# A second residual row, the inverse of x1 ahead of the mask, splits cut into quarters, and the projection ahead of the turn of queries and keys

## The chip, the cores and the metric

The kernel runs on one core of one Trainium2 chip. It is one launch in float32 (fp32r for the large products). The metric is the device time of the launch in microseconds (us), the median of several runs.

## The reference, cut to what matters

4096 tokens of 256 features go through a causal linear attention with 16 heads, a layer norm, a mixture of 8 experts (the best 2 for each token) with one shared expert, and a second layer norm.

```python
def _kernel(x, gamma, beta):                       # features of queries and of keys
    xn = (x - x.mean(-1)) / (jnp.std(x, ddof=1) + 1e-06)
    return jnp.square(gamma * xn + beta)
qkv = x @ Wqkv + bqkv
q, k, v = jnp.split(qkv, 3, axis=2)
kerq, kerk = _kernel(q, ...), _kernel(k, ...)      # then 16 heads of 16
kv  = jnp.cumsum(jnp.einsum('bhtf,bhtg->bhtfg', kerk, vh), axis=2)
out = jnp.einsum('bhtf,bhtfg->bhtg', kerq, kv)
Z   = 1.0 / (jnp.einsum('bhtf,bhtf->bht', kerq, jnp.cumsum(kerk, axis=2)) + 1e-06)
x   = layernorm(x + (out * Z) @ Wo + bo)           # "x1"
# feed-forward: the shared expert for all rows, 2 of 8 experts for each row
g, u = x @ wg.T, x @ wu.T ; y = (silu(g) * u) @ wd.T
x   = layernorm(x + shared + routed)
```

## The kernel before, in words

The tokens are 32 tiles of 128 rows. The first third of the run is the attention loop: 32 steps, written out in Python, one for each tile. Each engine has its own instruction stream, whose order is the order of the calls in that engine's function `step`, and the streams meet in semaphores. Work of different tiles overlaps in one step: with `now` the tile n, `last` is n-1, `before_last` n-2, `after` n+1, `second` n+2, `third` n+3.

What each engine does in step n:

- **PE** (TensorE, `step` above L840): scores of `now` (L686), values of `after` (L648), the turn of the inverse denominators of `last` (`turn_inverses`, L737), queries and keys of `second` (`qk`, L648), the turn of queries and keys of `after` (`turn_qk`, L673), the output projection of `last` (`project`, L746), attention of `now` (`attend`, L705, L710), denominators (L717), and the state's sums (L728).
- **DVE** (VectorE): denominator and its inverse for `last` (L1340, L1346), the state (L1361), the causal mask of `now` in two halves (`mask`, L1322) with `attn_out` of `last` between them (L1354), the statistics of `second` (L1297, L1303), with `x1_inverse` (L1387) and `x1_shift` (L1391) of `before_last` between their parts, the residual of `last` (`residual`, L1372), the inverse and shift for `second` (L1308 to L1314), and two running sums of keys of `after` (`key_sums`, L1333) around the layer norm's statistics of `last` (L1378, L1383).
- **ACT** (ScalarE): spread inverses (L1019), copies (L1008, L981), the high part of x (L1071), key rows (`key_rows`, L998), logits and x1 of `before_last` (`make_logits` L1025, `make_x1` L1030), the features of keys and then of queries of `after` (L991), with the standard deviation of `second` (L961) between them, the normalisation of `second` (L969), the bias (L974), and the standard deviation of x1 of `last` (L1013).
- **POOL** (GpSimd): key rows before squaring (`affine_keys`, L497, L499), x plus bias (L518, L519), the low part of x (L490), the queries spread over pairs of heads (`pair_queries`, L506), the products for the denominators (`products`, L535).

The row before the layer norm stands in one buffer `res` of 264 columns. `residual` of tile n-1 writes it and waits until ACT has read the row of tile n-2 in `make_logits` and `make_x1`. These wait for `x1_inverse` and `x1_shift`, which stand behind the second half of the mask on DVE.

A product in fp32r takes each operand as a high and a low part. Three operands of the shared expert, of 128 x 1024 each (gate, up, down), are split in the attention loop: ACT writes the high part in one instruction at the end of steps 11, 13 and 23 (`split_shared_hi`, L1062, L1065), and POOL the low part at the end of steps 12, 14 and 24 (`split_shared_lo`, L524, L528). The same splits for the 8 experts' gates and ups are made in the shared feed-forward stage behind the loop, where DVE writes the low part (`split_lo`, L1289).

Behind the loop stand the shared expert for 26 tiles, 71 tiles of routed rows with the weights of one expert each, and the last 6 tiles of the shared expert; the change touches there only `split_lo`.

Of the kernel before, what the change touches and what calls it, by code (L numbers as in the profile page):

```python
# [5 lines left out]
ALU = mybir.AluOpType  # L6
ACT = mybir.ActivationFunctionType
AX_X = mybir.AxisListType.X
F32 = mybir.dt.float32
# [30 lines left out]
def post_ln_block(nc, xT, x, wqkv, bqkv, gb_cols, bv_cols, gk_row, bk_row, wo, bo, router, router_bias, ffn_w,  # L40
# [31 lines left out]
    with ExitStack() as ctx:  # L72
# [66 lines left out]
        with ExitStack() as place:  # L139
# [42 lines left out]
            res = at("res", [C + E])  # L182
# [73 lines left out]
        def x1_row(t):  # L256
# [7 lines left out]
        names = """down_hi_done down_lo_done hT_lo_done w_hi_done w_lo_done x_hi_done x_lo_done consts_set masks_set tables_set wqkv_loaded bqkv_loaded params_loaded gu_loaded zero_set zero_filled down_loaded hi_done lo_done  # L264
# [8 lines left out]
        (down_hi_done, down_lo_done, hT_lo_done, w_hi_done, w_lo_done, x_hi_done, x_lo_done, consts_set,  # L273
         masks_set, tables_set, wqkv_loaded, bqkv_loaded, params_loaded, gu_loaded, zero_set, zero_filled,
         down_loaded, hi_done, lo_done, bank_set, half_hi_done, bias_put, bv_spread, bv_mm, bv_eps_set,
# [54 lines left out]
        split_step = (12, 14, 24)  # L330
# [113 lines left out]
        def _(pool):  # L444
# [76 lines left out]
            def split_shared_lo(which):  # L521
                if which < 2:
                    pool.wait_ge(hi_done, which + 1)
                    pool.tensor_tensor(shared_lo[:, which, :], shared_raw[:, which, :], shared_hi[:, which, :].bitcast(F32),  # L524
                                       ALU.subtract).then_inc(lo_done, 1)
                else:
                    pool.wait_ge(down_hi_done, 1)
                    pool.tensor_tensor(down_lo[:, :], down_raw[:, :], down_hi[:, :].bitcast(F32),  # L528
                                       ALU.subtract).then_inc(down_lo_done, 1)
# [111 lines left out]
        def _(pe):  # L641
# [164 lines left out]
            def step(near):  # L806
# [149 lines left out]
        def _(act):  # L956
# [65 lines left out]
            def make_logits(t):  # L1022
                i = t.index
                act.wait_ge(ln_inv_done, i + 1)
                act.activation(logits[:, i, :], res[:, C:], ACT.Copy, scale=ln_inv[:, :]).then_inc(logit_done, 1)  # L1025

            def make_x1(t):
                i = t.index
                act.wait_ge(ln_shift_done, i + 1)
                act.activation(x1_row(t)[:, 0:C], res[:, 0:C], ACT.Identity, scale=ln_inv[:, :],  # L1030
                               bias=ln_shift[:, i:i + 1]).then_inc(x1_done, 1)
# [27 lines left out]
            def split_shared_hi(which):  # L1059
                if which < 2:  # L1060
                    act.wait_ge(gu_loaded, 16)
                    act.activation(shared_hi[:, which, :], shared_raw[:, which, :], ACT.Copy).then_inc(hi_done, 1)  # L1062
                else:
                    act.wait_ge(down_loaded, 16 * (E + 1))
                    act.activation(down_hi[:, :], down_raw[:, :], ACT.Copy).then_inc(down_hi_done, 1)  # L1065
# [7 lines left out]
            def step(near):  # L1073
# [211 lines left out]
        def _(dve):  # L1285
            def split_lo(j):
                which, e = CHUNKS[j]
                dve.wait_ge(hi_done, j + 3)
                dve.tensor_tensor(expert_words(which, LOW, e), raw_words(which, e), expert_words(which, HIGH, e).bitcast(F32),  # L1289
                                  ALU.subtract).then_inc(lo_done, 1)  # L1290
# [73 lines left out]
            def residual(t):  # L1364
# [5 lines left out]
                wait(dve, x1_done, i)  # L1370
                wait(dve, logit_done, i)
                dve.tensor_tensor(res[:, :], wo_ps, xb_sb[:, b, :], ALU.add).then_inc(res_done, 1)  # L1372

            def x1_stats(t):
# [3 lines left out]
                dve.bn_stats(ln_stats[:, :], res[:, 0:C]).then_inc(ln_stats_done, 1)  # L1378
# [33 lines left out]
            def step(near):  # L1412
                now, after, second = near(0), near(1), near(2)
                last, before_last = near(-1), near(-2)
                if last:
# [3 lines left out]
                    add_state(last, 1)  # L1419
                mask(now, 0)  # L1420
# [369 lines left out]
```

## Time and profile before

| | |
|---|---|
| median of 3 runs | 835.18 us (833.53 to 835.19) |
| profiled execution, its own time | 838.73 us |
| span of the profiled execution | 837.0 us |
| granted TensorE clock, mean | 0.978 |
| PE busy | 779.0 us, 93% |
| PE weight loads (PEld) | 635.8 us, 76% |
| DVE busy | 597.3 us, 71% |
| ACT busy | 476.4 us, 57% |
| POOL busy | 406.7 us, 49% |

All times of the trace count from the first instruction of the span; the runs' time also holds what lies around the span (838.73 against 837.0 us here). The span is read in stages: the start and the first three steps of the attention loop up to about 47 us, the loop's steps 3 to 31 up to about 290 us, then the feed-forward stages. A step of the attention loop is counted from one group of score matmuls (L686) on PE to the next. Matmuls are pipelined, so the time that one took on PE is read from its start to the start of the next rather than from its duration.

### The profile page before, as it was taken

To read this page: it belongs to the slowest core of one execution; us is meant where nothing else is said; L and a number is where in the kernel's file an instruction comes from. 1 tells how busy PE (TensorE), PEld (TensorE's weight loads), DVE (VectorE), ACT (ScalarE), POOL (GpSimd) and SP (SyncE) were. 2 spreads that over 40 slices of the span, in tenths; PEclk is the share of its full clock that TensorE was granted. 3 is DMA by queue.
4 is the path that set the end of the run, shared out by engine and by line. 5 is a ranking of instruction groups with operands and counts; after the bars stand their busy time and mean duration, and the time that the engine had idled before them with its cause. 6 is when DMAs were issued, how large, how long until landed. Compare 5 with 4: busy or idle time off the path is not lost.

```text
span 837.0 us, 20966 instructions
## 1 busy us (share of the span) xinstructions
PE 779.0 (93%) x6510; PEld 635.8 (76%) x6510; DVE 597.3 (71%) x1482; ACT 476.4 (57%) x1023; POOL 406.7 (49%) x583
## 2 busy tenths in 40 slices
PE   7899998999999998999979999999999999999981
PEld 6666666666666677888868888888888888888870
DVE  5688888788888877766547676666676667766665
ACT  5567676676757463554425655565555655555534
POOL 6546566665665303788714444444444444443305
PEclk9899999999999999999989999999999999999997
DMA  4544321212210113775513333333333323333365
GB/s 127 183 186 177 121 78 56 61 51 68 75 40 20 53 48 103 230 222 191 173 64 72 62 53 52 53 62 53 51 52 57 58 44 60 53 51 52 70 208 201
DMA packets 54870, 77.25 MB, mean 92 GB/s; under 512 B 6784, under 2 KB 47872, under 8 KB 53632
## 3 DMA queue, kind: packets, MB, share of 16 engines
q1 hardware_dynamic: 35296, 45.37, 17.0%
q0 software_dynamic: 13296, 17.87, 12.7%
q10 hardware_dynamic: 6192, 12.85, 5.3%
q8 instruction: 56, 0.92, 0.4%
q14 instruction: 30, 0.25, 0.1%
HBM read 39.41 MB, written 36.66 MB: 91 GB/s over the span
## 4 chain that ended last, share of the span: by engine, by line
PE 40%; POOL 24%; issue 18%; DMA 7%; DVE 5%; ACT 4%; POOLq 0%; ACTq 0%; SPq 0%; DVEq 0%
PE psum L796 19%; PE psum L890 11%; POOL slot_rows L577 9%; DMA in_sb<-slot_rows 4%; PE psum L871 3%; POOL q_pair L506 3%; POOL prod L535 2%; POOL k_affine L497 2%; PE psum L781 2%; POOL xT_lo L490 2%; POOL xb_sb L519 2%; POOL sum_rows L614 2%; PE psum L648 1%; POOL k_affine L499 1%; DVE f_stats L1700 1%
## 5 line engine op out<-in xcount | busy, mean ns | idle before, releaser
L1604 DVE TENSOR_TENSOR down_lo<-down_sb,down_hi 128x1024 fp32r<-128x1024 f32 x71 | 87.0, 1226 | 85.3 <-ACT down_hi L1184 85.3
L890 PE MATMUL psum<-down_hi,hT_hi 128*128 128x256 f32 x412 | 125.6, 305 | 3.0 <-DVE hT_lo L1403 3.0
L614 POOL DMA_INDIRECT sum_rows<-y_sb,back_index x71 | 111.8, 1574 | 23.0 <-issue 23.0
L1184 ACT ACTIVATE down_hi<-down_sb 128x1024 fp32r x71 | 75.2, 1059 | 75.1 <-PE psum L890 75.1
L890 PE MATMUL psum<-down_hi,hT_lo 128*128 128x256 f32 x412 | 115.5, 280 | 0.0
L890 PE MATMUL psum<-down_lo,hT_hi 128*128 128x256 f32 x412 | 115.3, 280 | 0.0
L570 POOL TENSOR_TENSOR turn<-ones 128x1 f32<-128x1 f32 x71 | 22.9, 323 | 182.0 <-ACT y_sb L1194 167.3
L1050 ACT ACTIVATE in_hi<-psum 128x256 fp32r<-128x256 f32 x103 | 39.6, 384 | 110.9 <-PE psum L781 110.9
L1410 DVE TENSOR_TENSOR h_sb<-psum,h_sb 128x512 f32<-128x512 f32 x103 | 71.1, 691 | 24.3 <-PE psum L796 16.4
L796 PE MATMUL psum<-up_all,in_hi 128*128 x284 | 88.0, 391 | 0.0
L1403 DVE TENSOR_TENSOR hT_lo<-psum,hT_hi 128x512 fp32r<-128x512 f32 x103 | 70.7, 686 | 21.5 <-ACT hT_hi L1173 21.4
L890 PEld LDWEIGHTS psum<-down_hi,hT_hi 128*128 128x128 f32 x412 | 78.1, 190 | 5.6 <-DVE hT_lo L1403 4.2
L1173 ACT ACTIVATE hT_hi<-psum 128x512 fp32r<-128x512 f32 x103 | 60.4, 586 | 36.9 <-PE psum L871 36.9
L890 PEld LDWEIGHTS psum<-down_lo,hT_hi 128*128 128x128 f32 x412 | 78.3, 190 | 0.0
L1322 DVE TENSOR_TENSOR scores<-psum,causal 128x1024 f32<-128x1024 f32 x64 | 77.7, 1216 | 0.7 <-PE psum L686 0.4
L890 PEld LDWEIGHTS psum<-down_hi,hT_lo 128*128 128x128 f32 x412 | 78.1, 190 | 0.0
L1057 ACT ACTIVATE h_sb<-psum 128x512 f32<-128x512 f32 x103 | 61.8, 600 | 25.1 <-PE psum L796 17.8
L506 POOL TENSOR_TENSOR q_pair<-kerT,head_of_pair 128x256 f32<-128x256 f32 x64 | 38.0, 616 | 73.9 <-ACT kerT L991 73.9
L577 POOL DMA_INDIRECT slot_rows<-x_all,position_i x52 | 62.8, 1208 | 16.1 <-issue 15.3
L871 PE MATMUL psum<-ident,h_sb 128*128 128x128 f32 x412 | 62.6, 275 | 6.2 <-DVE h_sb L1410 6.2
L796 PE MATMUL psum<-gate_hi,in_hi 128*128 x142 | 62.6, 441 | 0.0
L796 PEld LDWEIGHTS psum<-up_all,in_hi 128*128 128x128 f32 x284 | 53.4, 188 | 11.7
(214 smaller groups left out, 2035.9 us busy)
## 6 DMA issues: line engine op xcount, KB each, us to landing
slot_rows<-zero_rows SPq DMA_DIRECT2D x8, 1174.5 KB, 5.5
in_sb<-slot_rows SPq DMA_DIRECT2D x71, 130.5 KB, 2.6
xT_sb<-xT SPq DMA_DIRECT2D x32, 128.0 KB, 3.6
x_sb<-x SPq DMA_DIRECT2D x32, 128.0 KB, 2.3
down_sb<-ffn_w SPq DMA_DIRECT2D x8, 512.0 KB, 4.1
gate_raw<-ffn_w ACTq DMA_DIRECT2D x8, 512.0 KB, 4.2
up_raw<-ffn_w ACTq DMA_DIRECT2D x8, 512.0 KB, 4.1
own_sb<-sum_rows SPq DMA_DIRECT2D x16, 256.0 KB, 5.6
```

Of the source, the lines that this page charges most:

```text
L506: pool.tensor_tensor(q_pair[:, b, a, :, :], kerT[:, b, a, :].unsqueeze(1).broadcast_to([P, 2, P]), head_of_pair[:, :].unsqueeze(2).broadca ...
L577: pool.indirect_dma_start(out=slot_rows, in_=x1_row(Tile(0, n)), in_offset=None, out_offset=bass.IndirectOffsetOnAxis(ap=position_i[:, k, ...
L614: pool.indirect_dma_start(out=sum_rows, in_=y_sb[:, b, :], in_offset=None, out_offset=bass.IndirectOffsetOnAxis(ap=back_index[:, m % 4:m % ...
L796: mm = pe.matmul(dst, x_part[:, b, a, :], w[:, words], start=a == 0 and n == 0, stop=a == halves - 1 and n == 2)
L871: mm = pe.transpose(hT_ps[:, m, :], h_sb[:, m * P:(m + 1) * P], ident[:, :])
L890: mm = pe.matmul(y_ps(i, t.parity == 0), h_part[:, m, :], w[:, m * C:(m + 1) * C], start=m == 0 and n == 0, stop=m == inner - 1 and n == l ...
L1057: act.activation(h_sb[:, :], src, ACT.Silu).then_inc(silu_done, 1)
L1184: act.activation(down_hi[:, :], words_of_expert, ACT.Copy).then_inc(part_hi_done, 1)
L1322: dve.tensor_tensor(scores[:, b, n * hpg:(n + 1) * hpg, :], score_ps[:, n * 2:n * 2 + 2, :].rearrange("p j (h t) -> p (j h) t", t=P), caus ...
L1403: dve.tensor_tensor(hT_lo[:, :, :], hT_ps, hT_hi[:, :, :].bitcast(F32), ALU.subtract).then_inc(hT_lo_done, 1)
L1410: dve.tensor_tensor(h_sb[:, :], src, h_sb[:, :], ALU.mult).then_inc(h_done, 1)
L1604: dve.tensor_tensor(down_lo[:, :], words_of_expert, down_hi[:, :].bitcast(F32), ALU.subtract).then_inc(part_lo_done, 1)
```

## The change

Four edits. (1) `res` gets two rows, one for even and one for odd tiles, and `residual` waits for the x1 and logits of one tile earlier. (2) DVE's `x1_inverse` and `x1_shift` of `before_last` move from between and behind the statistics to a place ahead of the mask. (3) The splits of the shared expert are cut into four pieces of 256 columns: ACT makes one in each of steps 9 to 12, 13 to 16 and 23 to 26, behind the high part of x and ahead of the key rows; POOL makes one at the end of each of steps 10 to 13, 14 to 17 and 24 to 27; `split_lo` on DVE issues four instructions of 256 columns one behind the other instead of one of 1024. (4) On PE `project(last)` moves ahead of `turn_qk(after)`.

```diff
-            res = at("res", [C + E])
+            res = at("res", [2, C + E])
...
-        split_step = (12, 14, 24)
+        split_step = (10, 14, 24)
+        QUARTERS = CHUNK // C
...
-            def split_shared_lo(which):
+            def split_shared_lo(which, q):
+                part = slice(q * C, (q + 1) * C)
+                pool.wait_ge(quarter_done, which * QUARTERS + q + 1)
                 if which < 2:
-                    pool.wait_ge(hi_done, which + 1)
-                    pool.tensor_tensor(shared_lo[:, which, :], shared_raw[:, which, :], shared_hi[:, which, :].bitcast(F32),
-                                       ALU.subtract).then_inc(lo_done, 1)
+                    lo = pool.tensor_tensor(shared_lo[:, which, part], shared_raw[:, which, part],
+                                            shared_hi[:, which, part].bitcast(F32), ALU.subtract)
+                    if q == QUARTERS - 1:
+                        lo.then_inc(lo_done, 1)
...
                 for which in range(3):
-                    if now.index == split_step[which]:
-                        split_shared_lo(which)
+                    if 0 <= now.index - split_step[which] < QUARTERS:
+                        split_shared_lo(which, now.index - split_step[which])
...
                 if second:
                     qk(second)
+                if last:
+                    project(last)
                 if after:
                     turn_qk(after)
-                if last:
-                    project(last)
...
-                act.activation(logits[:, i, :], res[:, C:], ACT.Copy, scale=ln_inv[:, :]).then_inc(logit_done, 1)
+                act.activation(logits[:, i, :], res[:, t.parity, C:], ACT.Copy, scale=ln_inv[:, :]).then_inc(logit_done, 1)
...
-                    act.activation(shared_hi[:, which, :], shared_raw[:, which, :], ACT.Copy).then_inc(hi_done, 1)
+                    act.activation(shared_hi[:, which, part], shared_raw[:, which, part], ACT.Copy).then_inc(quarter_done, 1)
...
                 if third:
                     split_x_hi(third)
+                for which in range(3):
+                    if 0 <= now.index - split_step[which] + 1 < QUARTERS:
+                        split_shared_hi(which, now.index - split_step[which] + 1)
                 if second:
                     key_rows(after)
...
                     x1_std(last)
-                for which in range(3):
-                    if now.index == split_step[which] - 1:
-                        split_shared_hi(which)
...
-                dve.wait_ge(hi_done, j + 3)
-                dve.tensor_tensor(expert_words(which, LOW, e), raw_words(which, e), expert_words(which, HIGH, e).bitcast(F32),
-                                  ALU.subtract).then_inc(lo_done, 1)
+                dve.wait_ge(hi_done, j + 1)
+                for q in range(QUARTERS):
+                    part = slice(q * C, (q + 1) * C)
+                    lo = dve.tensor_tensor(expert_words(which, LOW, e)[:, part], raw_words(which, e)[:, part],
+                                           expert_words(which, HIGH, e).bitcast(F32)[:, part], ALU.subtract)
+                lo.then_inc(lo_done, 1)
...
-                wait(dve, x1_done, i)
-                wait(dve, logit_done, i)
-                dve.tensor_tensor(res[:, :], wo_ps, xb_sb[:, b, :], ALU.add).then_inc(res_done, 1)
+                wait(dve, x1_done, i - 1)
+                wait(dve, logit_done, i - 1)
+                dve.tensor_tensor(res[:, b, :], wo_ps, xb_sb[:, b, :], ALU.add).then_inc(res_done, 1)
...
                     add_state(last, 1)
+                if before_last:
+                    x1_inverse(before_last)
+                    x1_shift(before_last)
                 mask(now, 0)
                 if last:
                     attn_out(last)
                 mask(now, 1)
                 if second:
                     qk_stats(second)
-                if before_last:
-                    x1_inverse(before_last)
-                if second:
                     qk_moments(second)
-                if before_last:
-                    x1_shift(before_last)
                 if last:
                     residual(last)
```

What moves on DVE is seen in one step of the loop. Before, from the inverse denominators (`inv_den`) to the residual (`res`); `ln_inv` is x1's inverse, and `routing<-ln_moments,ln_inv` is x1's shift:

```order
L1361 SCALAR_TENSOR_TENSOR state<-psum,head_of_pair,state 128x2x16
L1346 RECIPROCAL inv_den<-den 128x16
L1361 SCALAR_TENSOR_TENSOR state<-psum,head_of_pair,state 128x2x16
L1322 TENSOR_TENSOR scores<-psum,causal 128x1024
L1354 SCALAR_TENSOR_TENSOR attnT<-num_sb,bv_eps,psum 128x128 x2
L1322 TENSOR_TENSOR scores<-psum,causal 128x1024
L1297 BN_STATS stats<-psum 128x6 x2
L1387 RECIPROCAL ln_inv<-ln_std 128x1
L1303 BN_AGGR moments<-stats 128x2 x2
L1391 SCALAR_TENSOR_TENSOR routing<-ln_moments,ln_inv 128x1
L1372 TENSOR_TENSOR res<-psum,xb_sb 128x264
```

The same stretch of DVE in the changed kernel:

```order
L1355 RECIPROCAL inv_den<-den 128x16
L1370 SCALAR_TENSOR_TENSOR state<-psum,head_of_pair,state 128x2x16
L1396 RECIPROCAL ln_inv<-ln_std 128x1
L1400 SCALAR_TENSOR_TENSOR routing<-ln_moments,ln_inv 128x1
L1331 TENSOR_TENSOR scores<-psum,causal 128x1024
L1363 SCALAR_TENSOR_TENSOR attnT<-num_sb,bv_eps,psum 128x128 x2
L1331 TENSOR_TENSOR scores<-psum,causal 128x1024
L1306 BN_STATS stats<-psum 128x6 x2
L1312 BN_AGGR moments<-stats 128x2 x2
L1381 TENSOR_TENSOR res<-psum,xb_sb 128x264
```

The inverse and the shift of x1 now stand ahead of the first half of the mask, and the residual follows the moments of queries and keys directly.

On PE, before, from the last product of queries and keys (L648) to the first part of the attention; `qkn` is what `turn_qk` turns, `attnT` what `project` projects:

```order
L648 MATMUL psum<-wqkv_hi,xT_lo 128x512
L673 MATMUL psum<-ident,qkn 128x128 x4
L746 MATMUL psum<-wo_sb,attnT 128x264 x2
L705 MATMUL psum<-scores,v_pair 32x128 x8
L710 MATMUL psum<-kerT,state 32x128 x4
L705 MATMUL psum<-scores,v_pair 32x128 x8
```

The same stretch of PE in the changed kernel:

```order
L653 MATMUL psum<-wqkv_hi,xT_lo 128x512
L751 MATMUL psum<-wo_sb,attnT 128x264 x2
L678 MATMUL psum<-ident,qkn 128x128 x4
L710 MATMUL psum<-scores,v_pair 32x128 x8
L715 MATMUL psum<-kerT,state 32x128 x4
L710 MATMUL psum<-scores,v_pair 32x128 x8
```

The projection of the last tile's attention rows (`wo_sb,attnT`) now comes ahead of the turn of queries and keys, and nothing else on PE moves.

## Rows read from the trace of the kernel before

**Rows 1.** Windows of the attention loop: us, busy us (count) by engine, PEclk, DMA, GB/s

```profile
47.20:278.46 231.26, 218.29 (x2871) 154.38 (x2863) 196.18 (x595) 161.04 (x435) 138.41 (x219) 0.99 0.25 80
...
158.44:167.72 9.28, 9.28 (x106) 6.79 (x106) 7.57 (x23) 6.12 (x17) 5.08 (x9) 0.82 0.28 93
```

**Rows 2.** Timeline of PE, a step without a split: start us, us, what [idle before]

```profile
105.50 1.24 PE L686 MATMUL psum<-q_pair,kerT 32*128 32x256 f32 x16 [0.16 <-issue]
...
107.91 0.44 PE L737 MATMUL psum<-ident,inv_rows 128*128 128x128 f32 x2 [0.21 <-ACT inv_rows L1019]
...
109.58 0.60 PE L673 MATMUL psum<-ident,qkn 128*128 128x128 f32 x4
...
110.02 1.06 PE L746 MATMUL psum<-wo_sb,attnT 128*128 128x264 f32 x4
...
111.00 0.64 PE L705 MATMUL psum<-scores,v_pair 128*32 128x128 f32 x16
...
113.87 1.24 PE L686 MATMUL psum<-q_pair,kerT 32*128 32x256 f32 x16
```

**Rows 3.** Timeline of PE, step 1, and the end of step 2

```profile
26.22 1.15 PE L686 MATMUL psum<-q_pair,kerT 32*128 32x256 f32 x16
...
28.16 0.38 PE L737 MATMUL psum<-ident,inv_rows 128*128 128x128 f32 x2
...
33.58 0.33 PE L728 MATMUL psum<-v_pair,ktok 128*32 128x32 f32 x16
...
46.94 0.33 PE L728 MATMUL psum<-v_pair,ktok 128*32 128x32 f32 x16
47.20 1.15 PE L686 MATMUL psum<-q_pair,kerT 32*128 32x256 f32 x16
```

**Rows 4.** Timeline of DVE around the same step

```profile
102.54 0.14 DVE L1387 RECIPROCAL ln_inv<-ln_std 128x1 f32<-128x1 f32 x1
...
104.16 0.43 DVE L1372 TENSOR_TENSOR res<-psum,xb_sb 128x264 f32<-128x264 f32 x1 [1.22 <-ACT x_all L1030]
...
104.90 0.52 DVE L1314 SCALAR_TENSOR_TENSOR shift<-moments,inv_std 128x2 f32<-128x2 f32 x1
...
106.95 0.13 DVE L1340 TENSOR_SCALAR den<-psum 128x16 f32<-128x16 f32 x1
...
107.45 1.21 DVE L1322 TENSOR_TENSOR scores<-psum,causal 128x1024 f32<-128x1024 f32 x1
108.58 0.60 DVE L1354 SCALAR_TENSOR_TENSOR attnT<-num_sb,bv_eps,psum 128x128 f32<-128x128 f32 x2
```

**Rows 5.** Timeline of ACT, the features of the keys in that step

```profile
103.48 0.79 ACT L991 ACTIVATE kerT<-psum,gb_sb 128x128 f32<-128x128 f32 x2
```

**Rows 6.** Timeline of POOL, the same step

```profile
104.79 1.19 POOL L506 TENSOR_TENSOR q_pair<-kerT,head_of_pair 128x256 f32<-128x256 f32 x2 [2.31 <-ACT kerT L991]
107.04 0.73 POOL L535 TENSOR_TENSOR prod<-kerT,ksumT 128x256 f32<-128x256 f32 x1 [1.06 <-DVE ksumT L1333]
```

**Rows 7.** Timeline of ACT and PE, then POOL, DVE and PE, beside the splits

```profile
123.99 1.04 ACT L1062 ACTIVATE shared_hi<-shared_raw 128x1024 fp32r<-128x1024 f32 x1
...
125.39 0.44 PE L737 MATMUL psum<-ident,inv_rows 128*128 128x128 f32 x2 [0.97 <-ACT inv_rows L1019]
...
133.39 2.40 POOL L524 TENSOR_TENSOR shared_lo<-shared_raw,shared_hi 128x1024 fp32r<-128x1024 f32 x1
...
136.55 0.73 POOL L499 TENSOR_TENSOR k_affine<-k_affine,bk_sb 128x256 f32<-128x256 f32 x1
...
136.84 0.46 DVE L1391 SCALAR_TENSOR_TENSOR routing<-ln_moments,ln_inv 128x1 f32<-128x1 f32 x1
...
140.34 1.24 PE L686 MATMUL psum<-q_pair,kerT 32*128 32x256 f32 x16 [0.95 <-ACT kerT L991]
```

**Rows 8.** Timeline of DVE in the shared feed-forward stage

```profile
343.55 1.22 DVE L1289 TENSOR_TENSOR gate_lo<-gate_raw,gate_hi 128x1024 fp32r<-128x1024 f32 x1
345.12 0.69 DVE L1410 TENSOR_TENSOR h_sb<-psum,h_sb 128x512 f32<-128x512 f32 x1 [0.36 <-PE psum L796]
```

More of the change, by code:

```diff
@@ L519, in residual_input @@
                 pool.tensor_tensor(xb_sb[:, b, 0:C], x_sb[:, b, :], bo_sb[:, 0:C], ALU.add).then_inc(xb_done, 1)
-            def split_shared_lo(which):
+            def split_shared_lo(which, q):
+                part = slice(q * C, (q + 1) * C)
+                pool.wait_ge(quarter_done, which * QUARTERS + q + 1)
                 if which < 2:
-                    pool.wait_ge(hi_done, which + 1)
-                    pool.tensor_tensor(shared_lo[:, which, :], shared_raw[:, which, :], shared_hi[:, which, :].bitcast(F32),
-                                       ALU.subtract).then_inc(lo_done, 1)
-                else:
-                    pool.wait_ge(down_hi_done, 1)
-                    pool.tensor_tensor(down_lo[:, :], down_raw[:, :], down_hi[:, :].bitcast(F32),
-                                       ALU.subtract).then_inc(down_lo_done, 1)
+                    lo = pool.tensor_tensor(shared_lo[:, which, part], shared_raw[:, which, part],
+                                            shared_hi[:, which, part].bitcast(F32), ALU.subtract)
+                    if q == QUARTERS - 1:
+                        lo.then_inc(lo_done, 1)
+                else:
+                    lo = pool.tensor_tensor(down_lo[:, part], down_raw[:, part], down_hi[:, part].bitcast(F32),
+                                            ALU.subtract)
+                    if q == QUARTERS - 1:
+                        lo.then_inc(down_lo_done, 1)
             def products(t):
@@ L1029, in make_x1 @@
                 act.wait_ge(ln_shift_done, i + 1)
-                act.activation(x1_row(t)[:, 0:C], res[:, 0:C], ACT.Identity, scale=ln_inv[:, :],
+                act.activation(x1_row(t)[:, 0:C], res[:, t.parity, 0:C], ACT.Identity, scale=ln_inv[:, :],
                                bias=ln_shift[:, i:i + 1]).then_inc(x1_done, 1)
@@ L1057, in silu, with split_shared_hi @@
                 act.activation(h_sb[:, :], src, ACT.Silu).then_inc(silu_done, 1)
-            def split_shared_hi(which):
+            def split_shared_hi(which, q):
+                part = slice(q * C, (q + 1) * C)
                 if which < 2:
                     act.wait_ge(gu_loaded, 16)
-                    act.activation(shared_hi[:, which, :], shared_raw[:, which, :], ACT.Copy).then_inc(hi_done, 1)
+                    act.activation(shared_hi[:, which, part], shared_raw[:, which, part], ACT.Copy).then_inc(quarter_done, 1)
                 else:
                     act.wait_ge(down_loaded, 16 * (E + 1))
-                    act.activation(down_hi[:, :], down_raw[:, :], ACT.Copy).then_inc(down_hi_done, 1)
+                    act.activation(down_hi[:, part], down_raw[:, part], ACT.Copy).then_inc(quarter_done, 1)
             def split_x_hi(t):
@@ L1287, in split_lo @@
                 which, e = CHUNKS[j]
-                dve.wait_ge(hi_done, j + 3)
-                dve.tensor_tensor(expert_words(which, LOW, e), raw_words(which, e), expert_words(which, HIGH, e).bitcast(F32),
-                                  ALU.subtract).then_inc(lo_done, 1)
+                dve.wait_ge(hi_done, j + 1)
+                for q in range(QUARTERS):
+                    part = slice(q * C, (q + 1) * C)
+                    lo = dve.tensor_tensor(expert_words(which, LOW, e)[:, part], raw_words(which, e)[:, part],
+                                           expert_words(which, HIGH, e).bitcast(F32)[:, part], ALU.subtract)
+                lo.then_inc(lo_done, 1)
             def qk_stats(t):
@@ L1377, in x1_stats @@
                 wait(dve, ln_aggr_done, i)
-                dve.bn_stats(ln_stats[:, :], res[:, 0:C]).then_inc(ln_stats_done, 1)
+                dve.bn_stats(ln_stats[:, :], res[:, t.parity, 0:C]).then_inc(ln_stats_done, 1)
             def x1_moments(t):
```

6 lines of the change are left out of this document (3 added, 3 removed).

## The prediction, made before the changed kernel was run

> **What bounds the kernel now.** I first read the windows by stage and took the attention loop, since three of the four edits stand there. Steps 3 to 29, 27 of them, take 231.26 us, 8.565 each, at a granted clock of 0.99 [rows 1]. PE is busy 218.29 us of it, which looks like a bound of its own. It is not: that sum counts pipelined durations, which overlap. The timeline of PE tells more. A step without a split takes 113.87 - 105.50 = 8.37 us [rows 2]. In step 1, where the operands were there early, the same sequence of matmuls ran from 26.22 to 33.58, and the last group of a step takes 47.20 - 46.94 = 0.26 us when nothing holds up the scores behind it [rows 3]. So PE needs 7.36 + 0.26 = 7.62 us a step and gets 8.37. The 0.75 us lie mostly in two places: scores to `turn_inverses` 2.41 us against 1.94 [rows 2, 3], and before the next scores. The idle time printed at L737 (0.21) understates it, since weight loads wait ahead of the matmul.
>
> Then I followed who is late, through the timelines of DVE, ACT and POOL. The circle closes on DVE and never passes through PE's own work [rows 4 to 6]: `ln_inv` at 102.54; ACT makes logits and x1 and only then the keys' features, 103.48 (0.94 us); POOL's `q_pair` 104.79 (1.31); DVE's `shift` ends at 104.90 + 0.52 = 105.42 (0.63); two key sums and statistics to `den` 106.95 (1.53); mask 107.45 (0.50). These legs are 4.91 us; the rest of the step, some 3.45, is mask, attention, mask and statistics back to back on DVE, up to the next `ln_inv`. In it DVE idles 1.22 us before `res`, waiting for ACT to have read the single row [rows 4]. That idle time alone is not the prize: DVE would next wait for ACT's standard deviation. The prize is that x1 leaves the way from DVE to the features.
>
> The splits come on top. A high part of 1.04 us on ACT delays the inverse rows, and PE idles 0.97 at L737; the low part of 2.40 us on POOL delays key rows, with them x1 and the features, and PE idles 0.95 at L686 [rows 7]. There are three of each, in six steps. One of these steps, 158.44 to 167.72, also ran at a granted clock of 0.82, that is partly at the lower level of 1.2 GHz, behind such an idle time [rows 1].
>
> **The change part by part.** *Two rows and x1 ahead of the mask.* `ln_inv` moves from behind the statistics to behind the denominators. ACT then makes logits and x1 in time in which it waited, and the features wait for nothing but `turn_qk`. The wait of `res` for x1 of its own predecessor goes; the one left, for the tile before, is met a step earlier.
>
> *The projection ahead of the turn.* It makes `turn_qk` later by its own time on PE, 111.00 - 110.02 = 0.98 us [rows 2]. That sits in the new circle, which I count from `turn_inverses`. To the projection it is 109.58 - 107.91 = 1.67; projection 0.98; the turn 0.60 and about 0.05 of semaphore, 0.65 [rows 2]; features to `q_pair` 1.31, to the end of `shift` 0.63, to `den` 1.53 [rows 4 to 6]; `den` to the next `turn_inverses` 107.91 - 106.95 = 0.96 [rows 2, 4]. The sum is 7.73 us. PE alone needs 7.62. So one is nearly as late as the other, and the step is 7.73.
>
> *A second circle through the attention.* `project` needs `attn_out`. Between `den` and the mask there were 0.50 us [rows 4]; now `x1_inverse` and `x1_shift` stand there too. What `x1_shift` costs there the trace doesn't show, but it shows this instruction beside POOL: begun at 136.84 during a POOL instruction that ends at 136.55 + 0.73 = 137.28, it took 0.46 us and ended at 137.30 [rows 7]. `shift`, of the same kind, ended just as the first half of `q_pair` did [rows 4, 6]. In its new place it starts about 0.6 us behind `den`, and POOL's `prod` covers 107.04 to 107.77 [rows 6]. I let it end with `prod`, 0.82 behind `den`. The mask and attention take 108.58 + 0.60 - 107.45 = 1.73 [rows 4], with a semaphore 0.05: projection possible at 2.60 behind `den`, while PE arrives at 0.96 + 1.67 = 2.63. It just fits. This circle is 2.60 + 0.98 + 0.65 + 1.31 + 0.63 + 1.53 = 7.70. Its ends: 0.1 less where POOL doesn't hold it, and 0.7 or 1.5 more where POOL's next one or two instructions of 0.73 keep it out (below).
>
> The Trainium skill bears on this spot (SBUF — State Buffer, Who interferes with whom): a VectorE instruction with two inputs in SBUF contends with a GpSimd instruction that reads SBUF, and whoever issues first blocks the other for the whole instruction. The trace agrees for `x1_shift`, 0.46 us and an end within 0.02 of POOL's [rows 7]. The rule speaks against this place, for POOL runs several instructions there back to back.
>
> *Splits in pieces.* The six long instructions go, and with them the idle times of about 0.95 at PE. Twelve steps get one piece on ACT, between 1.04 / 4 = 0.26 and about 0.4, and one on POOL, between 2.40 / 4 = 0.60 and 0.73, the time of a POOL instruction of 256 columns [rows 7]; I take 0.73. POOL's is hidden by its wait of 2.31 us before `q_pair` [rows 6], and ACT's by the time that it now waits for `turn_qk`. But key rows, logits and x1 stand behind both and ahead of the features, and little is left over: I charge 0.05 a step, 0.6 in all. If nothing hid them it would be 12 x 0.73 = 8.8 us.
>
> *Four instructions on DVE in the feed-forward stage.* 16 splits of 1.22 us each. Three more starts, at about 0.06 each, are 0.2 us a split, and DVE waits 0.36 us for PE right behind [rows 8]. Hidden but for the first, where routing work stands behind it: 0.2 us. Uncovered it would be 3.2.
>
> *Loads.* SP's loads are released by POOL's `xb_sb` and low part of x, which keep their distance to `prod` (a piece later in twelve steps). The DMA share is 0.25 in this stage [rows 1], and ACT's copy of x has more than a microsecond of slack against the key rows. I count nothing. Steps 0 to 2 wait for loads of the start and gain nothing. Steps 30 and 31 have no `qk`, so the projection waits for the attention there as the turn did: 0, with 0.5 us either way.
>
> *The sum.* 27 x 7.73 = 208.7 against 231.26, 22.6 less; plus 0.6 and 0.2 makes 21.8 less. The profiled execution took 838.73 us (span 837.0), so 816.9 by its own time; it lies 3.6 above the median of 835.18, and from that the forecast is 813.4. Everything behind the loop starts 21.8 earlier in the same order.
>
> **The rivals.** *A: as forecast*, a step between 7.62 (PE alone: 27 x 0.11 = 3.0 better, 810.4) and 7.85. For it: every leg of the new circle is one that the trace of before shows, under the same neighbours. Chance 0.62.
>
> *B: the small margins don't hold.* Three circles are within 0.11 us of each other, with 0.03 left at the projection; pieces that are not hidden, or a step near 8.0, give 8.8 or 27 x 0.27 = 7.3 back: 821 to 822. Against it: waits of POOL and ACT are long. Chance 0.20.
>
> *C: `x1_shift` is kept out by the first of POOL's key-row instructions too.* It ends 0.73 later, the second circle is 8.43, 27 steps take 227.6, only 3.7 less, and the kernel takes 831 to 832. Against it: `shift` got in between two POOL instructions that ran back to back [rows 4, 6]. Chance 0.09.
>
> *D: slower.* The same instruction is kept out by both, to 2.28 behind `den`. Then the circle is 7.70 + 1.46 = 9.16, 27 steps take 247.3, 16 more, and with 0.8 for the pieces 852. It decides from where the step passes 8.565, that is once the mask starts more than 0.82 + 0.87 = 1.7 us behind `den`. It is what the skill's rule gives if POOL's next instruction counts as issued first. Chance 0.05.
>
> *E: no change.* The lower clock comes in more of the steps than before: a step that had it took 9.28 [rows 1], 1.5 above 7.73, and 14 of them would eat the gain, 835. Against it: in 27 steps the clock was 0.99 on average, and PE will idle less. Chance 0.04.
>
> **How the numbers follow.** A change of 0.2%, 1.7 us, is what measurement can tell from none. Faster: A, B and C, 0.91, and a little of E, 0.92. Same 0.03. Slower 0.05. The likeliest is A, 813.4. The range is to hold 8 in 10: from 808.5, PE's own 7.62 with 2 us for the start and the clock, to 823, which takes in B; C, D and E are left out, 0.18.
>
> **What would show it.** A step of 7.7 us in PE's timeline, no wait of `res` for x1, PE idle at L737 (of before) near nothing; features of the keys right behind `turn_qk`; `x1_shift` ending with `prod` and not later; no step above 8.0 near the pieces; `gate_lo` in four pieces with DVE still waiting for PE. The prediction is wrong if the step stays above 7.9, if the mask starts over 1.0 us behind `den`, or if the feed-forward stages change by more than 1 us.

## The result, and the profile after

The changed kernel took 811.4 us (median of 4 runs, 809.75 to 811.65), the kernel before 834.87 us beside it. The ratio is 0.9718, with a 95% interval of 0.9701 to 0.9735: 23.5 us less, where 21.8 less and 813.4 were forecast. The profiled execution took 811.51 us, with a span of 809.7; that of before 838.73 and 837.0. The two profiles thus differ by 27.3 us, more than the medians, because the profiled execution of before lies 3.9 us above its median and this one at its own.

The total came out close. Where it came from did not. Counted from score matmuls to score matmuls on TensorE, the profiles give:

| stretch | before | after | difference | forecast |
|---|---|---|---|---|
| start to the scores of step 3 | 47.20 | 46.21 | -1.0 | 0 |
| steps 3 to 29 | 231.26 | 215.10 | -16.2 | -22.0 |
| step 30, to the scores of step 31 | 8.15 | 7.89 | -0.3 | 0 |
| everything behind | 550.4 | 540.5 | -9.9 | +0.2 |

These windows of the changed kernel show the second line of the table, and then its steps 23 and 24 (columns: us, busy us and count by engine PE, PEld, DVE, ACT, POOL, then PEclk, DMA share, GB/s). They answer to [rows 1]:

```profile
46.21:261.31 215.10, 210.17 (x2871) 156.41 (x2863) 199.95 (x595) 164.75 (x445) 140.18 (x227) 0.98 0.27 87
200.60:212.78 12.18, 7.75 (x116) 5.75 (x107) 6.89 (x23) 5.65 (x18) 4.42 (x8) 0.95 0.22 66
212.78:222.93 10.15, 10.15 (x106) 7.79 (x106) 8.09 (x23) 6.66 (x19) 5.36 (x9) 0.73 0.09 27
```

27 steps at 215.10 us are 7.97 each, but 23 of them take 7.67 or 7.68 and two take 12.18 and 10.15. The second of these runs at a granted clock of 0.73. Steps 8 and 9 take 8.04 and 8.18; these are no matter of the clock, which is 1.00 from 76 to 100 us, but of a load (below).

The timeline of PE in a common step, which answers to [rows 2]:

```profile
100.81 1.15 PE L691 MATMUL psum<-q_pair,kerT 32*128 32x256 f32 x16
...
102.74 0.40 PE L742 MATMUL psum<-ident,inv_rows 128*128 128x128 f32 x2
...
104.36 1.10 PE L751 MATMUL psum<-wo_sb,attnT 128*128 128x264 f32 x4
105.30 0.60 PE L678 MATMUL psum<-ident,qkn 128*128 128x128 f32 x4
...
108.48 1.15 PE L691 MATMUL psum<-q_pair,kerT 32*128 32x256 f32 x16
```

From 100.81 to 108.48 are 7.67 us. No row here waits for the inverse rows: scores to `turn_inverses` are 1.93 us, against 1.94 in the undisturbed step of [rows 3]. The timeline of DVE in the same step, which answers to [rows 4]:

```profile
101.75 0.13 DVE L1349 TENSOR_SCALAR den<-psum 128x16 f32<-128x16 f32 x1
...
102.43 0.16 DVE L1400 SCALAR_TENSOR_TENSOR routing<-ln_moments,ln_inv 128x1 f32<-128x1 f32 x1
102.51 1.22 DVE L1331 TENSOR_TENSOR scores<-psum,causal 128x1024 f32<-128x1024 f32 x1
103.65 0.59 DVE L1363 SCALAR_TENSOR_TENSOR attnT<-num_sb,bv_eps,psum 128x128 f32<-128x128 f32 x2
...
106.30 0.43 DVE L1381 TENSOR_TENSOR res<-psum,xb_sb 128x264 f32<-128x264 f32 x1
...
107.27 0.62 DVE L1323 SCALAR_TENSOR_TENSOR shift<-moments,inv_std 128x2 f32<-128x2 f32 x1
```

And of ACT and POOL, which answer to [rows 5, 6]:

```profile
105.94 0.81 ACT L996 ACTIVATE kerT<-psum,gb_sb 128x128 f32<-128x128 f32 x2 [0.70 <-PE psum L678]
```

```profile
101.83 0.73 POOL L540 TENSOR_TENSOR prod<-kerT,ksumT 128x256 f32<-128x256 f32 x1 [1.06 <-DVE ksumT L1342]
...
107.26 1.19 POOL L507 TENSOR_TENSOR q_pair<-kerT,head_of_pair 128x256 f32<-128x256 f32 x2 [1.62 <-ACT kerT L996]
```

`res` has lost its wait for x1. `x1_shift` starts at 102.43 and ends at 102.59, 0.03 behind `prod` (101.83 + 0.73 = 102.56), 0.84 behind `den`; the mask starts 0.76 behind `den`. The features wait for PE's turn and nothing else.

Three things were not foreseen. The first is the long step. The timelines of ACT, SP and PE:

```profile
203.03 0.41 ACT L1077 ACTIVATE xT_hi<-xT_sb 128x256 fp32r<-128x256 f32 x1
209.46 0.42 ACT L1071 ACTIVATE down_hi<-down_raw 128x256 fp32r<-128x256 f32 x1 [6.02 <-DMA down_sb<-ffn_w]
```

```profile
205.41 0.35 SPq L398 DMA_DIRECT2D down_sb<-ffn_w  x1
```

```profile
212.78 2.09 PE L691 MATMUL psum<-q_pair,kerT 32*128 32x256 f32 x16 [4.43 <-ACT kerT L996]
```

In step 23 ACT comes to the first piece of the shared expert's down weights and waits 6.02 us. That piece needs only `down_raw`, loaded long before. But the semaphore counts all nine down loads, and the last of them is issued at 205.41 by SP and lands 4.0 us later. ACT holds the key rows, x1 and the features behind it, so PE idles 4.43 us and then runs with a low clock.

The second, of the same kind and smaller, is in step 8. The timelines of SP and ACT there:

```profile
81.93 2.38 SPq L393 DMA_DIRECT2D down_raw<-ffn_w  x1
84.66 0.36 SPq L365 DMA_DIRECT2D xT_sb<-xT  x1
```

```profile
89.30 0.42 ACT L1077 ACTIVATE xT_hi<-xT_sb 128x256 fp32r<-128x256 f32 x1 [2.18 <-DMA xT_sb<-xT]
```

The transposed x is issued 3.6 us behind the load of x before it (81.08), where in the step before it was 1.9 (75.35 and 73.40), in a stretch in which the DMA share is 0.58 to 0.65: the load of `down_raw` stands between the two and takes SP 2.38 us to issue. ACT waits 2.18 us for it, and the key rows, x1 and the features stand behind. The kernel before issues `down_raw` at the same place (1.90 us) and ACT waits there too, 1.40 us, with more room around it. Here it costs 0.4 us in step 8 and 0.5 in step 9, whose inverse rows are late in their turn.

The third lies in the feed-forward stage. GpSimd sends the rows to their experts there, in 64 indirect DMAs. The groups of instructions on POOL, of before, and of the changed kernel (out<-in xcount | busy us, mean ns | idle before):

```profile
L577 POOL DMA_INDIRECT slot_rows<-x_all,position_i x52 | 62.8, 1208 | 16.1 <-issue 15.3 <-POOL x_all L585 0.8
L577 POOL DMA_INDIRECT slot_rows<-x_side,position_i x12 | 13.0, 1082 | 3.7 <-issue 3.7
```

```profile
L582 POOL DMA_INDIRECT slot_rows<-x_all,position_i x52 | 51.7, 993 | 16.1 <-issue 15.3 <-POOL x_all L590 0.8
L582 POOL DMA_INDIRECT slot_rows<-x_side,position_i x12 | 11.7, 977 | 3.7 <-issue 3.7
```

The means show less than the timeline does. Here is POOL before, beside the split of [rows 8] that DVE runs from 343.55 to 344.77, and PE some 80 us later:

```profile
342.39 0.98 POOL L577 DMA_INDIRECT slot_rows<-x_all,position_i  x1 [0.31 <-issue]
343.68 1.93 POOL L577 DMA_INDIRECT slot_rows<-x_all,position_i  x1 [0.30 <-issue]
345.91 0.97 POOL L577 DMA_INDIRECT slot_rows<-x_all,position_i  x1 [0.31 <-issue]
```

```profile
426.16 0.69 PE L781 MATMUL psum<-ident,in_sb 128*128 128x128 f32 x2 [4.32 <-DMA in_sb<-slot_rows]
```

A send takes 0.97 us, but one that meets a split waits until the split ends and then does its work. 16 of the 64 sends do, and each ends 0.83 to 0.85 us behind the end of its split; 11 of them, which begin with the split, take 1.90 to 1.97 us, the others, which meet it later, 1.30 to 1.68. The last send ended at 422.43, and PE waited 4.32 us for the first routed rows, with a granted clock of 0.50 behind (426 to 432 us). In the changed kernel a send that meets a quarter takes 1.00 to 1.2 us:

```profile
327.12 1.00 POOL L582 DMA_INDIRECT slot_rows<-x_all,position_i  x1 [0.30 <-issue]
```

From the first send to the end of the last are 83.1 us instead of 95.6, and PE has no wait for routed rows at that place.

### The profile page after: what moved, and what is told of

Read it like the earlier page. It is cut to its first block, busy times and chain, and to the rows that moved or that the text cites. A ratio compares the mean times of both kernels' runs of the same rounds, so it can differ in the third digit from the quotient of the medians.

```text
span 809.7 us, 21031 instructions
## 1 busy us (share of the span) xinstructions
PE 767.9 (95%) x6510; PEld 636.1 (79%) x6510; DVE 607.1 (75%) x1530; ACT 479.5 (59%) x1032; POOL 395.0 (49%) x592
## 4 chain that ended last, share of the span: by engine, by line
PE 77%; DMA 6%; DVE 6%; ACT 4%; issue 3%; POOL 2%; SPq 1%; ACTq 0%; POOLq 0%; DVEq 0%
PE psum L801 28%; PE psum L895 15%; PE psum L653 8%; PE psum L876 5%; PE psum L691 4%; PE psum L710 4%; PE psum L751 3%; PE psum L786 3%; DMA in_sb<-slot_rows 2%; PE psum L715 2%; PE psum L722 2%; PE psum L678 2%; DMA xT_sb<-xT 1%; DVE f_stats L1707 1%; POOL sum_rows L619 1%
## 5 line engine op out<-in xcount | busy, mean ns | idle before, releaser
L609 POOL CAST back_index<-in_sb 128x1 int32<-128x1 f32 x71 | 52.5, 740 | 20.8 <-DMA sum_rows<-y_sb 15.5
```

## The experiments

Each of the 11 kernels is given with its median and its ratio to the kernel before, measured beside it on the same chip. Medians of different chips are set side by side only roughly. Where a step is given, it is read from PE's timeline, scores to scores.

**Is it the splits on VectorE that gained behind the loop?** The edit on the kernel before (the same four instructions as in the change), and the reverse on the changed kernel:

```diff
-                dve.tensor_tensor(expert_words(which, LOW, e), raw_words(which, e), ...)
+                for q in range(4):
+                    part = slice(q * CHUNK // 4, (q + 1) * CHUNK // 4)
+                    lo = dve.tensor_tensor(expert_words(which, LOW, e)[:, part], raw_words(which, e)[:, part], ...)
...
```

> The kernel before, with only the low parts of the experts' gates and ups on VectorE cut into four instructions of 256 columns. Theory P (a VectorE instruction of 1024 columns with both inputs in SBUF holds up GpSimd's indirect sends: every third took 1.93 instead of 0.97 us): the sends take 1.0 to 1.2 us, the last of 64 ends some 12 us earlier, TensorE's wait of 4.32 us for the first routed rows and the low clock behind it go, and the kernel takes about 10 us less than before, 825. Rival Q (the feed-forward stage got faster because the attention loop ended earlier, against other transfers): no change, 834 to 836.

> The changed kernel with these low parts in one instruction of 1024 columns again. Theory P: the sends beside it take 1.93 us again, TensorE waits some 4 us for the first routed rows, about 10 us more than the changed kernel, 821. Rival Q: 811 to 812.

With quarters the kernel before takes 827.42 us against 834.19, ratio 0.9924 (0.9907 to 0.9941). The sends take 83.4 us from the first to the end of the last, none over 1.22, and PE's wait is gone. Without quarters the changed kernel takes 816.23, ratio 0.9784 (0.973 to 0.9837), against 0.9718 with them; 16 sends are long again, 95.6 us in all, and the wait is back, here in PE's timeline of the changed kernel without quarters:

```profile
407.35 0.69 PE L786 MATMUL psum<-ident,in_sb 128*128 128x128 f32 x2 [4.21 <-DMA in_sb<-slot_rows]
```

Theory P holds in both directions: the sends and PE's wait show it. Its size was set too high, and it is known only roughly. The medians say 6.8 and about 5 us, and the profiles, behind the loop, 10.2 (550.4 against 540.2) and 8.0 (548.5 against 540.5). A third pair, further down, is x1 ahead alone and the same with quarters: 2.9 us by the ratios, with intervals that overlap, and 3.9 in the profiles (544.7 against 540.8). PE's wait of 4.2 to 4.3 us stands in all three profiles without quarters; what else they differ in stays open.

**How does it depend on the length, and on the inputs?** Two instructions of 512 columns in place of four of 256:

> The changed kernel with the low parts of the experts' gates and ups in two instructions of 512 columns instead of four of 256. Theory P (an indirect send that meets such an instruction waits until it ends; whole instructions of 1.2 us cost 0.96 us each, quarters 0.05 to 0.25): the sends beside it take 1.2 to 1.5 us, the last send ends 3 to 6 us later than with quarters, TensorE just doesn't wait for it or waits under 1 us, 811 to 813. Rival (it is the work on VectorE as a whole that counts and not its longest piece): sends as with one instruction, 816.

812.43 us, ratio 0.9724 (0.9698 to 0.975): no difference to quarters that can be told. In the trace of halves all but one of the sends that are held up take 1.2 to 1.4 us (POOL, and DVE beside it):

```profile
333.57 0.97 POOL L582 DMA_INDIRECT slot_rows<-x_all,position_i  x1 [0.30 <-issue]
334.85 1.32 POOL L582 DMA_INDIRECT slot_rows<-x_all,position_i  x1 [0.31 <-issue]
```

```profile
334.65 1.28 DVE L1297 TENSOR_TENSOR gate_lo<-gate_raw,gate_hi 128x512 fp32r<-128x512 f32 x2
```

From the first send to the end of the last are 86.8 us, between 83.1 and 95.6. So the send waits for the end of one instruction, and the next does not keep it out. Then, on the changed kernel, one more instruction ahead of the quarters in each split:

```diff
+                wait(dve, probe_done, j)
+                dve.tensor_reduce(probe[:, 0:1], down_sb[:, 0, :], AX_X, ALU.max).then_inc(probe_done, 1)
```

> The changed kernel with one more VectorE instruction ahead of the four quarters of each expert split: a maximum over 1024 columns of a weight row in SBUF, an instruction about as long as the whole split was, but with one input in SBUF instead of two. It delays the hidden product behind it, so the time is not what counts. Theory P1 (the second SBUF input is what keeps the send out): the sends stay at 0.97 to about 1.25 us, none near 1.9. Rival P2 (any long VectorE instruction on SBUF does): some 15 sends take 1.9 us again. Either way TensorE waits for the hidden product in these steps, and the kernel takes 5 to 15 us more than the changed one.

820.0 us in one run, against 833.95 beside it. The traces of DVE and of POOL in this kernel:

```profile
337.86 1.21 DVE L1298 TENSOR_REDUCE probe<-down_sb 128x1 f32<-128x1024 f32 x1
```

```profile
337.02 0.97 POOL L584 DMA_INDIRECT slot_rows<-x_all,position_i  x1 [0.31 <-issue]
338.30 0.97 POOL L584 DMA_INDIRECT slot_rows<-x_all,position_i  x1 [0.30 <-issue]
```

The maximum is as long as the old split, 1.21 us, and two sends run into it at their plain 0.97; over the stage no send is longer than 1.20. So neither VectorE's being busy nor its reading SBUF holds up a send. The added instruction also has a small output, which this run does not tell apart from the missing second input. The trace of the changed kernel does: `h_sb` there has 512 columns of output in SBUF, as a half has, but one of its two inputs in PSUM. DVE, and POOL beside it:

```profile
337.36 0.69 DVE L1419 TENSOR_TENSOR h_sb<-psum,h_sb 128x512 f32<-128x512 f32 x1
```

```profile
337.42 0.97 POOL L582 DMA_INDIRECT slot_rows<-x_all,position_i  x1 [0.30 <-issue]
```

The send keeps its 0.97 us, where one that meets a half takes 1.2 to 1.4. P1 stands: two inputs in SBUF hold up a send.

**The wait for the loads.** On the changed kernel:

```diff
-            sp.dma_start(down_raw[:, :], ffn_w[E, :, GU:]).then_inc(down_loaded, 16)
+            sp.dma_start(down_raw[:, :], ffn_w[E, :, GU:]).then_inc(down_raw_loaded, 16)
...
-                    act.wait_ge(down_loaded, 16 * (E + 1))
+                    act.wait_ge(down_raw_loaded, 16)
```

TensorE's later wait for all down weights then counts 16 * E.

> The changed kernel with a semaphore of its own for the load of the shared expert's down weights, so that its first piece on ScalarE waits for that load alone and not for all nine. Theory S: steps 22 and 23 took 12.18 and 10.15 us for this wait and the low clock behind it; both fall to 7.68, 7.0 us less than the changed kernel, 804.4. Rival T (the transfers themselves are late at that place, the wait only shows it): ScalarE or TensorE then waits for the next tile's x there and at most half of it is won, 808 or more.

806.01 us, ratio 0.9672 (0.9627 to 0.9718): 5.4 less than the changed kernel by the medians, 3.8 by the ratios, whose intervals overlap, and neither is the 7.0 of the forecast. The steps decide. The two that the expectation calls 22 and 23 are 23 and 24 in the count used here; all of steps 10 to 29 take 7.67 or 7.68, these two included. The window of the 27 steps in this kernel:

```profile
46.20:253.62 207.42, 207.35 (x2873) 154.50 (x2863) 199.66 (x595) 164.27 (x445) 139.83 (x227) 1.00 0.28 90
```

207.42 us at a clock of 1.00. Theory S holds; 215.10 - 207.42 = 7.7 in the profiles, of which 7.0 are these two steps and 0.6 steps 8 and 9, whose load came a little earlier here. Behind the loop this profile takes 543.0 us against 540.5, and so its span is only 5.2 shorter.

**What sets the step of 7.68?** On the changed kernel, `turn_qk` ahead of `project` again:

```diff
-                if last:
-                    project(last)
                 if after:
                     turn_qk(after)
+                if last:
+                    project(last)
```

> The changed kernel with the turn of queries and keys ahead of the projection again. Theory U (the step of 7.68 us is the circle from the denominators over mask, attention, projection, turn, features and key sums, 7.67 by the trace of after; TensorE alone needs 7.62): the projection's 0.94 us leave the circle, the step falls to 7.62, 1.6 us less, 809.8. Rival V (7.68 is TensorE's own time): same, 811.4. Rival W (the order is what made the step short): a step of 7.9 or more, 6 us slower.

809.42 us, ratio 0.9709 (0.9666 to 0.9751). The step is 7.60 to 7.63, mean 7.62, in 24 of the 27 steps; the others are step 9 and the two of the wait for the loads. PE's timeline of this kernel, one step:

```profile
107.82 1.15 PE L691 MATMUL psum<-q_pair,kerT 32*128 32x256 f32 x16
...
109.76 0.38 PE L742 MATMUL psum<-ident,inv_rows 128*128 128x128 f32 x2
...
111.36 0.60 PE L678 MATMUL psum<-ident,qkn 128*128 128x128 f32 x4
111.79 1.06 PE L751 MATMUL psum<-wo_sb,attnT 128*128 128x264 f32 x4
...
115.43 0.93 PE L691 MATMUL psum<-q_pair,kerT 32*128 32x256 f32 x12
```

The trace shows U: 7.61 us, TensorE's own time. The change's own order of projection and turn cost 0.06 us a step (7.68 against 7.62). By the medians alone (2.0 us, with intervals that overlap) it would not be certain. Where the 0.06 us arise is seen in PE's weight loads in the changed kernel, in the step from 100.81:

```profile
104.30 0.74 PEld L751 LDWEIGHTS psum<-wo_sb,attnT 128*128 128x128 f32 x4 [0.20 <-DVE attnT L1363]
```

The weight load of the projection waits for `attnT`, 0.06 us behind its end at 103.65 + 0.59 = 104.24, and so it does in each of the 18 steps between 61 and 200 us. The turn then starts 4.49 us behind the scores; in step 1, where `attnT` was there early, it started 4.43 behind them.

**Which edit opens the circle?** One row again in the changed kernel; x1's inverse and shift ahead of the mask alone, on the kernel before; and both of them back behind the mask in the changed kernel (the three edits are the lines on `res`, and on `x1_inverse` and `x1_shift`, of the diff above, backward or forward).

> The changed kernel with one residual row again, and the wait for x1 and logits of the tile before. Theory R (with x1's inverse ahead of the mask ScalarE has read the row well before the next residual: in the trace of after x1 ends at 105.22 and the residual starts at 106.30, so the second row carries nothing): same, 811 to 812. Rival: the single row puts ScalarE's x1 back on the way, 2 us or more slower.

> The kernel before with x1's inverse and shift ahead of the mask and nothing else: one row, long splits, the turn ahead of the projection. Theory X (the bound of before is the circle through x1, and this edit alone opens it): steps without a split fall from 8.36 to TensorE's 7.62, 21 steps by 0.74, 15.5 us less than before, 818 to 820. Rival Y (it takes the second row or the new order of the projection too): steps of 8.0 or more, 827 or more.

> The changed kernel with x1's inverse and shift back between the statistics, behind the mask; two rows, quarters and the projection ahead stay. Theory X: the circle through x1 is whole again, the step is 8.36, 27 x 0.68 = 18 us more than the changed kernel, 829. Rival Z (the wait of 1.22 us of the residual was the cost, and the second row takes it away): steps of 7.7 to 8.0, 812 to 820.

One row: 811.74 us, ratio 0.9708 (0.9657 to 0.9758), the step 7.68 as with two. The second row carries nothing. x1 ahead alone: 812.68 us, ratio 0.9728 (0.9662 to 0.9794), as much as the whole change by the medians. Its window of 27 steps:

```profile
46.66:256.27 209.61, 207.40 (x2872) 153.26 (x2862) 196.99 (x595) 162.59 (x434) 138.92 (x218) 1.00 0.28 89
```

209.61 us against 231.26: the common steps fall to 7.62. I had expected 15.5 us and left the steps with long splits as they were, but they fall too: eight steps with or beside a long split, not six, go from between 8.93 and 9.28 to between 7.72 and 8.91. This loop is 5.5 us shorter than that of the changed kernel: there the wait for the loads and the new order cost more than the pieces give. Its sends are long, and PE waits 4.27 us for routed rows. x1 behind the mask with the other three edits: 832.18 us, ratio 0.9964 (0.9938 to 0.9991), steps of 8.36 and, where there is a piece, 8.59; the wait for the loads makes two longer ones here too, 12.51 and 9.65. The timeline of DVE in this kernel:

```profile
112.59 0.17 DVE L1317 TENSOR_SCALAR std_eps<-std 128x2 f32<-128x2 f32 x1 [1.05 <-ACT std L966]
```

The wait of `res` is gone, and the idle time stands one instruction further on, at ACT's standard deviation, 1.05 us. Theory X holds and Z falls: the second row moves the wait along DVE and does not shorten the step.

**What do the pieces in the loop give, and do the good parts add?** The kernel before with x1 ahead and with quarters on VectorE only; and the changed kernel with its own semaphore for the loads and the turn first.

> The kernel before with two of the four edits: x1's inverse and shift ahead of the mask, and the experts' low parts in quarters. One row, long splits of the shared expert, the turn ahead of the projection. If the parts add: TensorE's 7.62 us in the steps without a split, 3.7 us over it in all for the long splits (as measured with x1 ahead alone), no wait for the first routed rows, no wait for the loads; about 808, between the changed kernel (811.4) and the best version (804.6). Rival: the pieces in the loop are worth more than that, 811 or more.

> The changed kernel with both improvements: a semaphore of its own for the shared expert's down weights, and the turn ahead of the projection. If they add: all 27 steps at 7.62, 5.4 us less than the changed kernel by the first and 2.0 by the second (as their runs measured), 804. Rival: TensorE without any wait meets the next circle or the transfers of x, and only one of the two is seen, 806.

The first takes 810.0 us, ratio 0.9693 (0.9673 to 0.9713), between the 808 of adding and the 811 of the rival, and the median does not decide. The trace does for the loop: the steps with or beside a long split take 7.72 to 8.91 and add up to 3.7 us over 7.62; that is what the pieces save. The second takes 804.6 us, ratio 0.9633 (0.9585 to 0.9682), the fastest of all. Its window of 27 steps:

```profile
45.88:251.52 205.64, 205.64 (x2872) 153.69 (x2862) 198.26 (x595) 163.69 (x443) 139.77 (x227) 1.00 0.28 91
```

205.64 us, 7.616 each, at a granted clock of 1.00: the 7.62 of the undisturbed step of [rows 3]. In the loop the two improvements add (215.10 - 205.64 = 9.5 us, where the semaphore alone gave 7.7 and the order gives 27 x 0.06 = 1.6), and the loop is now bound by TensorE alone. No step is longer than 7.63, step 9 with its piece included; in the kernel with x1 ahead and quarters, which has no piece there, step 9 takes 8.20. So it is the late load and not the piece that makes steps 8 and 9 long in the changed kernel.

## Why the prediction was right in the total, and where its steps missed

- *What bounds the loop: right.* The circle ran over x1 and DVE. Opening it alone (x1 ahead) brought the step to TensorE's 7.62; closing it again brought back 8.36.
- *The step, 7.73 forecast: 7.68.* The second circle, forecast at 7.70, is the one that binds, not the first at 7.73: the projection's weight load waits for `attnT`. In the changed kernel it reads 104.36 - 101.75 = 2.61 from `den` to the projection (2.60 forecast), 105.30 - 104.36 = 0.94 (0.98), 105.94 - 105.30 = 0.64 (0.65), 107.26 - 105.94 = 1.32 (1.31), 107.27 + 0.62 - 107.26 = 0.63, and 1.54 (1.53) from the end of `shift` to `den`: 7.68. In the first circle the leg from `den` to the turn was taken with its small waits; in the changed kernel the inverse rows end 0.90 behind `den` and PE comes after them.
- *The place of `x1_shift`: right.* It ends 0.02 to 0.03 us behind `prod` in each of the 18 steps between 60 and 200 us, as [rows 7] let expect. Rivals C and D, in which POOL keeps it out longer, did not come.
- *The projection ahead of the turn: counted rightly as part of the circle, but not as a loss.* The prediction's own sums show that without its 0.98 every circle is under 7.62. It didn't say so.
- *The two rows: wrong in credit.* The wait of `res` was said to go with them. With one row and x1 ahead it goes as well, because ACT reads the row earlier; with two rows and x1 behind the mask it only gives way to a wait for ACT's standard deviation, 1.05 us.
- *The long splits: counted in six steps, they lengthen eight.* The sum does not suffer, since it starts from the whole window of before.
- *Pieces in the loop: 0.6 forecast as a charge, 0 measured.* The steps with pieces take 7.68 as the others do, but for the two behind the wait for the down loads and for step 9, which is the lap behind a late load. Against long splits they save 3.7 us, which was inside the forecast.
- *Loads, counted as nothing: wrong, 7.9 us.* 0.9 are steps 8 and 9: the slack of ACT's copy of x against the key rows, over a microsecond in common steps, is not there where the load itself is late. 7.0 are steps 23 and 24: the prediction looked at SP's queue and not at what ACT's first piece waits for. In the kernel before, the down split ran at 227.81, at the end of ACT's work for step 23; the last of the nine loads was issued at 223.02, and such a load lands 4.1 us later in the median, so the wait had just been met. The change moved the first piece to the middle of that step, ahead of the last load.
- *Four instructions on DVE in the feed-forward stage: wrong in sign, 0.2 us forecast as a cost.* They are worth 3 to 7 us by the medians and 4 to 10 in the profiles, three pairs of kernels taken together. The prediction weighed them against DVE's cushion before the hidden product only. The long sends stood in the trace of before and were not read.

The prediction named as signs of being wrong a feed-forward stage that changes by more than 1 us, and as a sign of being right no step above 8.0 near the pieces. Everything behind the loop took 9.9 us less and step 23 took 12.18, so by its own signs it was wrong in these two terms, the loads and the four instructions. The two, +7.9 and -9.9 in the profiles, nearly cancel. The common steps, at 7.68, gave about what was forecast. The middle of the range was hit partly by luck.

## What to carry to other kernels

Find the circle of waits that repeats each step and move the instruction that links two engines' chains, here two tiny ones; here a second buffer for the waiting instruction only moved the wait. When a wait is moved earlier, look up everything that its semaphore counts: one that counts later loads too turns a finished load into a stall. When GpSimd issues indirect DMAs on the path, cut VectorE's long instructions with two inputs in SBUF.

## What the runs showed of the hardware

An indirect send of GpSimd (0.97 us) that meets a VectorE `tensor_tensor` with both inputs in SBUF waits until this ends. Beside 1024 columns it takes 1.30 to 2.0 us and ends 0.83 to 0.85 us behind the `tensor_tensor`; beside 512 columns it takes 1.2 to 1.4 us, beside 256 up to 1.22. It stays at 0.97 beside a reduction of 1024 columns with one input, and beside a `tensor_tensor` of 512 columns with one of its inputs in PSUM. The Trainium skill (SBUF — State Buffer, Who interferes with whom) has contention between such a VectorE instruction and GpSimd's reads, but reports that a `tensor_tensor` did not stall a DMA issued from GpSimd. For these indirect sends the traces show that it does, and the measurement decides; no run here has a plain DMA issued from GpSimd beside such an instruction.

Once PE had idled 4.43 us, the granted clock of the step behind was 0.73, and that step took 10.15 us instead of 7.68: the idle time cost as much as half of itself again.
